# A factorization tower on one core: gathers spaced, other ring sizes, and fewer units with samples on partitions

## The edit

It moves 16 units a block from the moving to the standing kind (80 and 120 in place of 96 and 104), makes the ring of rows 16 duos long in place of 12, `x` 22 in place of 24 and `fprod` 8 in place of 9. The plan holds the mean distance of gathers at 1.6 us over any four, hurried ones too, and in the first block a memset of a spare tile follows each gather on POOL. Several constants of the plan differ.

```diff
--- before.py
+++ after.py
@@ -41,15 +41,15 @@
 M1, M2 = H1 // P, H2 // P
 
 
-MOVED = [0, 4, 5, 7, 8]
+MOVED = [0, 3, 4, 6, 7]
 FOLD = 2 * 8
 GROUP = 4
 HALF = GROUP // 2
-X_SLOTS = 24
-ROW_SLOTS = 12
+X_SLOTS = 22
+ROW_SLOTS = 16
 WF_SLOTS, WR_SLOTS = 4, 2
 U_SLOTS = 3
-FPROD_SLOTS = 9
+FPROD_SLOTS = 8
 
 Z_SPARE = 2
 
@@ -197,20 +197,20 @@
 T_PROD, T_VSUM, T_PART, T_COPY, T_RELU = 1.131, 1.127, 0.48, 0.58, 0.69
 T_GATHER, T_ROWS, T_FOLD = 1.25, 2.5, 3.3
 
-T_PACE, AHEAD_OF = 1.7, 1.0
+T_PACE, PACE_OVER, AHEAD_OF = 1.6, 4, 1.0
 LAG_PE, LAG_DVE, LAG_ACT, LAG_POOL = 0.225, 0.15, 0.09, 0.08
 T_FIRST = 4.3
 T_HOT, T_BUILD, T_TABLE, T_TABLES = 0.423, 0.35, 5.5, 2.8
 
-LEAD, LEAST, ROWS_LEAD = 4, 2, 3
-
-STALL, GAP = 0.05, 0.2
-
-MLP_GAP, MLP_PACE = 4, 14
+LEAD, LEAST, ROWS_LEAD = 8, 1, 5
+
+STALL, GAP = 0.05, 0
+
+MLP_GAP, MLP_PACE = 8, 12
 
 AHEAD, BEHIND = 0, 6
 
-A_MOST, P_MOST = 1.5, 2
+A_MOST, P_MOST = 2, 1
 
 
 def tail_of(b):
@@ -234,7 +234,8 @@
         self.queue = {e: [] for e in "VAP"}
         self.parts = []
         self.gathered, self.built = 2 * SUBS * HOT, 0
-        self.gather_at, self.main_at, self.paced = 0.0, [], 0
+        self.gather_at, self.main_at, self.paced = [], [], 0
+        self.need = 0
         self.f_units, self.r_units = [], []
         self.rows_of = {}
         self.mode = "main"
@@ -271,20 +272,23 @@
             free = self.rows_free(v) if v < DUOS * NB else None
             fold = self.queue["P"][0] if self.queue["P"] else None
             fold_at = max(self.pool_t, self.prod_at[fold]) if fold is not None else None
-            hurry = v - len(self.turned_at) < ROWS_LEAD
+            hurry = v - self.need < ROWS_LEAD
             gather_at = None
             if free is not None:
-                gather_at = max(self.pool_t, free, self.gather_at + (T_GATHER if hurry else T_PACE))
+
+                gather_at = max(self.pool_t, free)
+                if len(self.gather_at) >= PACE_OVER:
+                    gather_at = max(gather_at, self.gather_at[-PACE_OVER] + PACE_OVER * T_PACE)
             if gather_at is not None and (fold is None or gather_at <= fold_at and hurry or
                                           gather_at + T_GATHER < fold_at or gather_at <= fold_at):
                 if gather_at >= until:
                     return
 
-                after = 0 if hurry else sum(at <= gather_at - AHEAD_OF for at in self.main_at)
+                after = 0 if v < DUOS else sum(at <= gather_at - AHEAD_OF for at in self.main_at)
                 self.pool.append(("gather", v, part, after if after > self.paced else 0))
                 self.paced = max(self.paced, after)
-                self.gather_at = gather_at
-                self.pool_t = gather_at + T_GATHER
+                self.gather_at.append(gather_at)
+                self.pool_t = gather_at + (T_PACE if v < DUOS else T_GATHER)
                 self.gathered += 1
                 if part == 2 * SUBS - 1:
                     self.arrived[v] = self.pool_t + T_ROWS
@@ -377,7 +381,7 @@
     def owner_of(self, u, ready):
         at = max(ready, self.dve_t)
         v = self.gathered // (2 * SUBS)
-        lead = v - len(self.turned_at)
+        lead = v - self.need
         idle = self.rows_free(v) is None if v < DUOS * NB else True
         backlog = len(self.parts) * T_PART + max(0.0, self.act_t - at)
         if self.slot_free("A") <= at and backlog <= A_MOST * T_PART * FOLD / 2:
@@ -521,12 +525,13 @@
         for b in range(NB):
             base, f, r = DUOS * b, 0, 0
             while f < NF or r < NR:
+                self.need = base + STANDING[min(f, NF - 1)][1]
                 self.run_pool(self.pe_t)
                 self.run_act(self.pe_t)
                 u = len(self.units)
                 turned = len(self.turned_at)
 
-                need = base + STANDING[min(f, NF - 1)][1]
+                need = self.need
                 ready_f = f < NF and need < turned
                 ready_r = r < NR and base + CHUNKS_R[MOVING[r][1]][1] < turned and (
                     self.arrived.get(base + 4 * CHUNKS_R[MOVING[r][1]][0] + 3, 9e9) <= self.pe_t + 1)
@@ -675,6 +680,7 @@
         mlp_sb = sb("mlp_sb", [P, W1_COLS + W2_COLS + M1 + M2 + M2])
         ident = sb("ident", [P, P])
         ones = sb("ones", [P, 62])
+        pause = sb("pause", [P, 2 * P])
         ids_all = sb("ids_all", [P, SUBS * NB, FIELDS], I32)
         row_of = sb("row_of", [P, 2, max(HOT_SPLIT)])
         z_sb = acts[:, 0:ZK + Z_SPARE, :]
@@ -706,6 +712,7 @@
         wf_in = [sem(f"wf_in{s}") for s in range(WF_SLOTS)]
         wr_in = [sem(f"wr_in{s}") for s in range(WR_SLOTS)]
         rows_free = sem("rows_free")
+        paused = sem("paused")
         ident_zero = sem("ident_zero")
         ident_done = sem("ident_done")
         ones_zero = sem("ones_zero")
@@ -820,6 +827,12 @@
                     rows[:, v % ROW_SLOTS, s, par * DIM:(par + 1) * DIM], None, tables[f],
                     bass.IndirectOffsetOnAxis(ap=ids_all[:, SUBS * b + s, f:f + 1], axis=0),
                 ).then_inc(rows_in[v % ROW_SLOTS], 16)
+                if v < DUOS:
+
+                    pauses = 2 * SUBS * (v - HOT) + part
+                    if pauses:
+                        pool.wait_ge(paused, pauses)
+                    nc.gpsimd.memset(pause[:], 0.0).then_inc(paused, 1)
 
             def sum_over_d(u):
```

## What the kernel has to compute

```python
def _L0_rec_ref(x, W):
    vi = x[:, i_idx, :]
    vj = x[:, j_idx, :]
    viW = jnp.einsum('bpd,pde->bpe', vi, W)
    return jnp.einsum('bpe,bpe->bp', viW, vj)

e = jnp.stack([tbl_0[ids[:, 0]], ..., tbl_39[ids[:, 39]]], axis=1)
z = _L0_rec_ref(e, L0_rec_W)
h = jnp.concatenate([z, dense_ctx], axis=1)
h = jnp.maximum(h @ W_top1 + b_top1, 0.0)
h = jnp.maximum(h @ W_top2 + b_top2, 0.0)
y = h @ W_top3
```

## Baseline

| what | value |
|---|---|
| median of 3 runs | 1223.68 us |
| the profiled execution's own time | 1223.87 us |
| its span | 1221.7 us |
| PE busy | 1182.1 us (97%) |
| DVE busy | 1020.0 us (83%) |
| ACT busy | 1037.1 us (85%) |
| POOL busy | 792.5 us (65%) |
| chain of waits, share of PE | 93% |
| moving units summed by ACT, DVE, POOL | 250, 68, 66 |
| granted TensorE clock | 0.996 |

### One profiled run, no edit

How to read it: one execution, slowest core, us unless ns; L and a number is a source line. 1 busy time by engine, 2 the same in 40 slices (tenths; PEclk the granted TensorE clock), 3 DMA queues, 4 the chain that set the end, 5 groups by cost and what they waited for, 6 DMA issues and landing times.

```text
span 1221.7 us, 23392 instructions
## 1 busy us (share of the span) xinstructions
PE 1182.1 (97%) x5656; PEld 431.7 (35%) x5656; DVE 1020.0 (83%) x939; ACT 1037.1 (85%) x8137; POOL 792.5 (65%) x1012
## 2 busy tenths in 40 slices
PE   3899999999999999999999999999999999999999
PEld 1333333333333333333333333333333333333333
DVE  4679999999899677889899887689989887788950
ACT  0039999999699999999969889999969999999961
POOL 6277777578777667677777777677777775225430
PEclk9899999999999999999999999999999999999999
DMA  4143233222223222222222222122223222111100
GB/s 154 62 136 80 68 78 79 73 66 62 67 72 78 56 67 60 66 64 63 67 73 78 67 70 57 50 68 71 64 65 84 62 64 59 37 53 53 53 5 1
DMA packets 65872, 80.96 MB, mean 66 GB/s; under 512 B 14772, under 2 KB 41396, under 8 KB 65608
## 3 DMA queue, kind: packets, MB, share of 16 engines
q1 hardware_dynamic: 44064, 55.14, 15.0%
q0 software_dynamic: 19456, 19.96, 8.8%
q10 hardware_dynamic: 2216, 4.36, 1.0%
HBM read 79.40 MB, written 0.01 MB: 65 GB/s over the span
## 4 chain that ended last, share of the span: by engine, by line
PE 93%; ACTq 3%; DVE 1%; ACT 1%; issue 1%; DMA 1%; POOL 0%
PE u_ps L908 31%; PE u_ps L904 29%; PE z_ps L925 16%; PE turn_ps L956 7%; PE turn_ps L876 3%; PE turn_ps L869 2%; ACTq L1150 2%; PE turn_ps L966 2%; PE u_ps L956 1%; ACTq L1148 1%; DMA rows<-in_tbl,ids_all 1%; DVE rprod_V L1043 1%; PE u_ps L966 1%; PE turn_ps L942 1%; ACT rprod_A L1105 0%
## 5 line engine op out<-in xcount | busy, mean ns | idle before, releaser
L1105 ACT ACTIVATE rprod_A<-rprod_A 128x64 f32<-128x64 f32 x4000 | 957.1, 243 | 36.9 <-DVE rprod_A L1043 35.8
L1105 ACT ACTIVATION_READ_ACCUMULATOR rprod_A<-rprod_A 128x1 f32 x4000 | 757.9, 189 | 0.0
L819 POOL DMA_INDIRECT rows<-in_tbl,ids_all x608 | 577.6, 950 | 247.5 <-issue 159.8
L1056 DVE TENSOR_TENSOR fprod<-u_ps,x 128x1024 f32<-128x1024 f32 x416 | 498.8, 1212 | 40.5 <-PE u_ps L908 40.5
L908 PE MATMUL u_ps<-x,wf_ring 64*128 64x512 f32 x1664 | 435.3, 609 | 9.8 <-DVE rprod_V L1043 7.1
L904 PE MATMUL u_ps<-wr_ring,x 64*128 64x512 f32 x1536 | 405.0, 615 | 0.1
L1043 DVE TENSOR_TENSOR rprod_A<-u_ps,rows 128x1024 f32<-128x1024 f32 x250 | 302.3, 1215 | 93.5 <-PE u_ps L904 93.4
L833 POOL TENSOR_TENSOR rprod_P<-rprod_P 128x512 f32<-128x512 f32 (+4 forms) x330 | 199.7, 605 | 130.6 <-DVE rprod_P L1043 109.3
L908 PEld LDWEIGHTS u_ps<-x,wf_ring 64*128 64x128 f32 x1664 | 146.9, 185 | 234.7 <-issue 161.7
L904 PEld LDWEIGHTS u_ps<-wr_ring,x 64*128 64x128 f32 x1536 | 134.0, 186 | 212.3 <-issue 123.6
L925 PE MATMUL z_ps<-fprod,ones 128*32 128x512 f32 x1664 | 207.0, 598 | 0.0
(11 more groups left out here) (34 smaller groups left out, 168.6 us busy)
## 6 DMA issues: line engine op xcount, KB each, us to landing
wf_ring<-in_w_standing SPq DMA_DIRECT2D x208, 128.0 KB
wr_ring<-in_w_moving SPq DMA_DIRECT2D x96, 256.0 KB
rows<-in_tbl,ids_all POOLq DMA_INDIRECT x608, 2.5
mlp_sb<-in_mlp SPq DMA_DIRECT2D x1, 2308.0 KB, 9.9
mlp_sb<-in_tbl ACTq DMA_DIRECT2D x6, 250.0 KB
rows<-in_first_ids ACTq DMA_DIRECT2D x4, 250.0 KB
rprod_P<-in_first_ids ACTq DMA_DIRECT2D x4, 250.0 KB
mlp_sb<-in_tbl ACTq DMA_DIRECT2D x2, 312.5 KB
```

Of the source, the lines that this page charges most:

```text
L819: nc.gpsimd.indirect_dma_start(rows[:, v % ROW_SLOTS, s, par * DIM:(par + 1) * DIM], None, tables[f], bass.IndirectOffsetOnAxis(ap=ids_all ...
L1056: nc.vector.tensor_tensor(fprod[:, f % FPROD_SLOTS], u_ps[:, bank:bank + 2, :], other, ALU.mult).then_inc(prods_done, 1)
L1105: op = nc.scalar.activation(of[:, j, :], of[:, j, :], ACT.Copy, accum_out=sums_at(u, j, 1))
```

## A guess before measuring

The prediction took DVE's products, reductions and waits for PE's sums as the bound. The main stretch was 905 + 18 + (190 - 16) = 1097 us against 1116; with 3 us for spacing and 1 for the tail it named 1207 us, range 1188 to 1222.

## Timing with the edit

Change in run time: +2.7%.

The changed kernel takes 1257.75 us, the median of 8 runs (1255.05 to 1258.40), against 1223.62 us before (8 runs). The ratio is 1.0274, with a 95% interval of 1.0262 to 1.0285: 34.1 us slower, where 17 us faster was forecast.

The account below looks back on a forecast made before the run.

Parts of the forecast that it names:

- Between two groups DVE sets the pace at 1.13 us a product, and PE's group of sums makes a hole of 0.94 us: Main stretch: eight products would fill 9.05 us, yet the cycle lasts 9.99 because DVE waits while PE sums.
- The 16 new holes cost 15 us: Four more sum groups a block on PE: 16 more DVE waits, 15 us, with 32 us more PE work.
- The old reductions cost 36 us net, and 52 fewer give back most of it: DVE's 68 reductions take 77 us, about 41 of it filling holes; after the change an estimated 16 remain.
- The sum of holes without reductions (175 us): DVE's waits without reductions: 98 us at 104 sum groups, 62 at twelve first-layer steps, roughly 15 at second-layer steps.
- Spacing the gathers costs 3 us in the first block: First block: gathers at 1.6 us in place of about 1.25 bring its duos late, adding 3 us of waiting.
- The ring of rows would hide gathers later, and the shorter ring of x costs nothing: After the first block: the longer row ring should hide gathers, with no size given; the shorter x ring costs nothing.
- The strongest way to a slower kernel: DVE reductions wholly in holes, PE the bound, 32 us of extra sums less about 10: 1245 us; slower 0.14.
- The sum: Whole kernel: main stretch 19 us less, 3 us added for spacing, 1 us for a later tail; predicted 1207 us.
- the tail: End of the kernel: a later tail takes the remaining 1 us.

## Looking back

### Why the prediction was wrong

(A unit is one product of W with x on PE into one of three pairs of PSUM banks, which DVE then multiplies out. A group of sums is the 16 matmuls on PE that sum four standing units over d; they lie on three or four 32-column strips of TensorE.)

The main cause of the slowdown is the price of the 16 new groups of sums on PE, which run on three strips where most others have four: at 2.70 us each they stop the supply of units to DVE and cost 1.79 us of its time, where a group of 1.85 us costs 0.94. With these 16 groups cut from 512 to 8 columns the changed kernel took 1228.37 us, 29.4 less. With the 80/120 split alone put into the old kernel it takes 1249.67 us, 26.3 of the 34.1 us lost; with the same split and the last chunk's sums on four strips in place of three, 1229.80.

| part of the change | us | from |
|---|---|---|
| split | +26.3 | 1249.67 - 1223.41 |
| spacing of hurried gathers and the order planned with it | +14.6 | 1257.75 - 1243.18 |
| rings and the other constants | -6.5 | 1243.18 - 1249.67 |
| sum | +34.4 | measured +34.1 |

The rows are steps of one chain of kernels, so their sum has to come out and tests nothing; taken in another order the steps could have other sizes. Four strips give back 19.9 of the split's 26.3 us, but not all of that is the change's: 8 of the 24 long groups were in the old kernel already, 6.8 us at 0.85 each. So that the 16 new groups have three strips and not four is worth about 13 us of the slowdown, and the same groups at the price of short ones another 13.

Point by point:

- *Between two groups DVE sets the pace at 1.13 us a product, and PE's group of sums makes a hole of 0.94 us.* Right, and the runs support it. The model, by hand for the 80/120 split alone in the old kernel: 16 new groups at 1.79 us are 28.6, less 30 reductions at 0.08 us, 26.2 us; measured 26.3. That it fits to a tenth is luck: by the starts of the products each of the last three blocks loses 8.2 to 8.7 us, where four groups at 1.79 give 7.2, and the first block gains 1.0. With all groups on four strips: 16 x 0.94, less 8 old long groups made 0.85 shorter, less 2.4, is 5.8 us; measured 6.3.
- *The 16 new holes cost 15 us.* This step failed. The price of the hole was right for a group of 1.85 us, but the new groups are the last of their block and run on three strips at 2.70 us. With the new groups cut to 8 columns the changed kernel fell by 29.4 us: 1.8 us a group. The forecast looked at the hole of one group length only, and the averaged 207 us over 416 units hid the eight long ones. The code said it: the chunk that holds the dense rows has three strips, and the number of tiles in it grows from 16 to 48. Eight tiles need two rounds on four strips and three on three, and their 1.85 and 2.70 us stand as 2 to 2.9. The Trainium skill ("TensorE: Matmul & The Clock Gate", "Measured speedup vs the span model") gives three matmuls on separate 32-column tiles as 2.38 times as fast as without the packing. This case's trace fits that in kind: a group's time follows its rounds and not the number of its matmuls, which is 16 in both.
- *The old reductions cost 36 us net, and 52 fewer give back most of it.* This step failed as well, and it carried the sign. The forecast booked 59 us of DVE work away and 25 us of holes reopened, a gain of 34 us; at the 0.08 us measured for one it is 2 to 4, and this is the largest part of the 51 us between forecast and result (17 faster and 34.1 slower). With the 68 reductions of the old kernel cut to 174 ns each, DVE lost 66 us of work and gained 55.5 us of waits, and the time fell by 5.6 us. The sum of holes without reductions (175 us) came from one long wait of 5.2 us and guessed counts; with the shortened ones 189.4 us were measured. The number of reductions was off too, 44 and not 16; with hurried gathers unspaced the plan gives 15. At 0.08 us apiece the right number would not have saved the forecast. Only the first block is dearer: its 25 reductions gave 6.1 of that kernel's gain.
- *Spacing the gathers costs 3 us in the first block.* The place was right, the size and the way were not. With the spacing taken away the changed kernel fell by 14.6 us; in the profiled executions 10.4 of 13.8 us are there by the 200th product. But late rows were not the way: the ninth gathered duo has its last gather at 113 us with and without spacing, and its transposes on PE at 144 with it and 124 without; over the block's 16 gathered duos the last gathers differ by 9 us at most either way, the transposes by up to 31. What remains is the order that the plan makes of its slower gathers, with 10 more reductions on DVE in the first block. Whether the order or those reductions cost more was not tried apart.
- *The ring of rows would hide gathers later, and the shorter ring of x costs nothing.* With spacing gone, the rings and constants together are worth 6.5 us. Which of them pays is open.
- *The strongest way to a slower kernel: reductions wholly in holes, the sums on PE, 1245 us.* That is nearly what happened, though for 16 long holes rather than all of 32 us on PE; PE's sums in fact grew by 44.9. It stood at 0.14 and deserved more: its first condition can be read from DVE's timeline of the old kernel, where behind a group of sums at 700.44 us a reduction runs from 702.52, the next product follows at 703.65, and no wait is left.
- *The sum.* The forecast's own terms, 19 us less, 3 for the spacing and 1 for the tail, give 15 us less and not the 17 that it named. This changes nothing in what failed.

### What to carry to other kernels

Where a fast producer and a steady consumer share a few buffers, side work on the producer costs its length less a part that is covered (here 0.9 us of 1.85 and of 2.70), and small work on the consumer that a plan puts into those holes costs almost nothing: do not count its removal as a gain before the holes are seen to close. Price added work at the place where it lands, not at the mean of its kind; here the last chunk of a block had another layout. A change of many parts is worth trying part by part: here the rings and constants helped, and the split and the spacing lost more. And where a plan fixes the order at build time, a slower step in the plan delays what stands behind it even when the chip is in time.

### What the runs showed of the hardware

- A group of 16 sum matmuls (128x512, 32 output columns each) took 1.85 us when spread over four column strips and 2.70 over three, with the mean of one matmul 598 ns in both; the same 16 at 8 columns took 0.30 us to the start of the next matmul.
- The granted clock was 0.994 to 0.999 in every kernel of this study, a spread of half a per cent beside a slowdown of 2.7%.
- A memset of 128x256 floats on POOL took 359 ns (128 of them in the changed kernel), and products on DVE kept their mean of 1211 to 1217 ns in all kernels.
